# Loading the feed-forward weights later on the odd cores, and adding one residual on VectorE in two halves

## The diff under test

The step at which the weights are loaded becomes part of the plan: 38 on even cores as before, 52 on odd ones. The residual of the last tile but one leaves GpSimd's program; VectorE adds it in two halves of 1024 columns, one after the second and one after the third quarter of the last tile. The store of that tile waits for both halves.

```diff
-W8_AT = 38
...
-         [64, 69, 73, 79, 80, 81], [18, 22, 33, 39], [13, 18]),
+         [64, 69, 73, 79, 80, 81], [18, 22, 33, 39], 38, [13, 18]),
...
-         [75, 86, 88], [25, 29, 33, 39], [13, 26]),
+         [75, 86, 88], [25, 29, 33, 39], 52, [13, 26]),
...
+            w.wait_ge("res_l", 1)
             store_out(sp, w, NQ - 2)
...
-                    if 0 <= i - W8_AT < 4:
-                        load_w8(i - W8_AT)
+                    if 0 <= i - pl.w8_at < 4:
+                        load_w8(i - pl.w8_at)
...
-            j = pl.NQ - 2
-            w.wait_ge("ln4", j + 1)
-            g.tensor_tensor(x1[j % 4][:, :], ffn(pl, j)[:, :], x1[j % 4][:, :], ALU.add
-                            ).then_inc(S["res_ok"], 1)
...
+            x, f = x1[(NQ - 2) % 4], ffn(pl, NQ - 2)
             for n in range(4):
                 tail_part(n)
+                if n in (1, 2):
+                    cols = slice((n - 1) * 1024, n * 1024)
+                    w.wait_ge("ln4", NQ - 1)
+                    v.tensor_tensor(x[:, cols], f[:, cols], x[:, cols], ALU.add
+                                    ).then_inc(S["res_l" if n == 1 else "res_ok"], 1)
```

More of the change, by code:

```diff
@@ L45, in __init__ @@
     def __init__(self, tiles, chunks, queries, jobs, rounds, copies, o_from, splits, combs,
-                 negs, wo_at, bias_at):
+                 negs, wo_at, w8_at, bias_at):
         self.tiles, self.chunks, self.queries, self.jobs = tiles, chunks, queries, jobs
@@ L156, in __init__ @@
         self.misc = {use: n for n, use in enumerate(uses)}
-        self.negs, self.wo_at, self.bias_at = negs, wo_at, bias_at
+        self.negs, self.wo_at, self.w8_at, self.bias_at = negs, wo_at, w8_at, bias_at
         self.bound_order = sorted(range(self.NC), key=lambda c: negs[c])
@@ L279 @@
            "ln2", "x1_ok", "ln3", "am_ok", "sc_ok", "rc_ok", "qt_ok", "qn_ok", "qx0", "qx1",
-           "f_mm", "f_ev", "fb_ok", "ln4", "res_ok", "tl_f", "tl_b", "ln5", "tl_s", "tl_a", "tl_ok",
+           "f_mm", "f_ev", "fb_ok", "ln4", "res_ok", "res_l", "tl_f", "tl_b", "ln5", "tl_s", "tl_a", "tl_ok",
            "out0", "out1", "out2", "out3", "out_l"])
```

## What the kernel has to compute

```python
def _L0_attn_ref(x, Wq, bq, Wk, bk, Wv, bv, Wo, bo):
    q = jnp.einsum('btc,hcd->bhtd', x, Wq) + bq[None, :, None, :]
    ...
    scores = jnp.einsum('bhtd,bhsd->bhts', q, k) * scale
    probs = jax.nn.softmax(scores + causal, axis=-1)
    y = jnp.einsum('bhts,bhsd->bhtd', probs, v)
    return y.transpose(0, 2, 1, 3).reshape(Bn, Tn, H * D) @ Wo + bo

def _L0_ffn_ref(x, weight, w_scale, bias):
    q, in_scale = per_token_quant_int8(x)
    acc = jnp.einsum('bsk,nk->bsn', q, weight, preferred_element_type=jnp.int32)
    out = acc.astype(jnp.float32) * in_scale * w_scale[:, 0] + bias
    return out.astype(jnp.float16)

x = x + _layernorm(_L0_attn_ref(_layernorm(x), ...))
x = x + _layernorm(_L0_ffn_ref(_layernorm(x), ...))
```

## Where the time went without the edit

| what | before |
|---|---|
| time, median of 3 (lowest to highest) | 2134.46 us (2134.2 to 2134.82) |
| the profiled execution's own time | 2134.21 us |
| its span (slowest core, core 3) | 2132.3 us |
| spans of the 8 cores | 2124.4 to 2132.3 us |
| TensorE busy (matmul) | 2056.4 us, 96% |
| ScalarE, VectorE, GpSimd busy | 51%, 44%, 11% |
| chain that ended last | PE 89%, DVE 3%, DMA 3%, ACT 2%, issue 2% |
| core 3: longest wait of TensorE from 1680 us on, for the load of `yj` | 13.5 us |
| core 3: issue of the four weight loads | 1750.6 to 1752.3 us |
| core 0: the same residual on GpSimd, and the slow add on VectorE beside it | 4.52 us, 4.45 us |

### Its profile

The page is one execution under the profiler, slowest core; times in us unless marked ns, Lnnn a source line. Parts: engine busy times, 40 slices in busy tenths (PEclk is TensorE's granted clock), DMA queues, the critical chain, the costliest instruction groups (busy, mean ns, idle before and its releaser), DMA issues.

```text
span 2132.3 us, 34225 instructions; the slowest of 8 cores (2124.4 to 2132.3 us)
## 1 busy us (share of the span) xinstructions
PE 2056.4 (96%) x11084; PEld 922.0 (43%) x11084; DVE 940.2 (44%) x1561; ACT 1091.4 (51%) x1557; POOL 231.9 (11%) x435
## 2 busy tenths in 40 slices
PE   4999999999999999999999999999999997999997
PEld 2455444444444444444444444444444432444443
DVE  4765222121234444443443443444344341677777
ACT  4865000000466666666666666666666675333332
POOL 1100000000010110110110110110110220011112
PEclk9999999999999999999999999999999998999998
DMA  8963421121102201211210220220220643434332
GB/s 265 310 217 124 96 60 50 38 77 40 35 6 44 47 14 37 45 24 27 45 29 22 45 43 8 45 45 6 45 46 5 138 111 147 143 91 116 118 104 85
DMA packets 152037, 159.41 MB, mean 75 GB/s; under 512 B 116784, under 2 KB 133168, under 8 KB 143408
## 3 DMA queue, kind: packets, MB, share of 16 engines
q1 hardware_dynamic: 143216, 119.38, 18.5%
q0 software_dynamic: 8640, 37.75, 8.4%
HBM read 142.43 MB, written 34.08 MB: 83 GB/s over the span
## 4 chain that ended last, share of the span: by engine, by line
PE 89%; DVE 3%; DMA 3%; ACT 2%; issue 2%; SPq 0%; POOL 0%; DVEq 0%; ACTq 0%; POOLq 0%
PE ps L817 28%; PE ps L804 18%; PE ps L852 13%; PE ps L869 12%; PE ps L996 6%; PE ps L980 5%; PE ps L883 4%; PE ps L913 1%; DMA stage<-wv_p 1%; ACT xT L1034 1%; DMA yt_h<-yT 1%; PE tp L784 1%; ACT P L1067 1%; DMA xin<-x_seq 1%; PE ps L833 1%
## 5 line engine op out<-in xcount | busy, mean ns | idle before, releaser
L1067 ACT ACTIVATE P<-ps,negb 128x512 bf16<-128x512 f32 (+2 forms) x1344 | 851.5, 637 | 409.2 <-PE ps L852 389.1
L817 PE MATMUL ps<-xT,wqk 128*128 128x512 bf16 (+1 forms) x2816 | 797.2, 375 | 0.0
L852 PE MATMUL ps<-kq 128*128 128x512 bf16 (+2 forms) x1344 | 479.1, 356 | 10.2 <-ACT P L1067 7.3
L869 PE MATMUL ps<-P,v_sb 128*128 128x512 bf16 (+2 forms) x1344 | 476.7, 355 | 0.0
L804 PE MATMUL ps<-wv,xT 128*128 128x512 bf16 x2048 | 450.5, 380 | 5.6 <-POOL wv L726 4.9
L817 PEld LDWEIGHTS ps<-xT,wqk 128*128 128x128 bf16 x2816 | 275.2, 98 | 265.2 <-issue 2.1
L1233 DVE TENSOR_SCALAR kq<-ps,bqk 128x512 bf16<-128x512 f32 (+1 forms) x176 | 128.5, 730 | 468.0 <-PE ps L817 468.0
L804 PEld LDWEIGHTS ps<-wv,xT 128*128 128x128 bf16 x2048 | 198.7, 98 | 242.5 <-issue 10.2
L852 PEld LDWEIGHTS ps<-kq 128*128 128x128 bf16 x1344 | 131.2, 98 | 222.5 <-issue 104.5
L1218 DVE TENSOR_TENSOR vst<-ps,bvb 128x512 bf16<-128x512 f32 x128 | 88.0, 688 | 273.2 <-PE ps L804 273.2
L869 PEld LDWEIGHTS ps<-P,v_sb 128*128 128x128 bf16 x1344 | 131.5, 98 | 146.1 <-issue 8.8
(11 more groups left out here) (91 smaller groups left out, 1113.5 us busy)
## 6 DMA issues: line engine op xcount, KB each, us to landing
xin<-x_seq SPq DMA_DIRECT2D x31, 1024.0 KB, 8.2
v_g<-vst SPq DMA_DIRECT2D x128, 128.0 KB, 1.8
v_sb<-v_g SPq DMA_DIRECT2D x16, 1024.0 KB, 6.0
x<-x_seq SPq DMA_DIRECT2D x11, 1024.0 KB, 5.0
out<-x SPq DMA_DIRECT2D x10, 1024.0 KB, 3.8
stage<-wv_p SPq DMA_DIRECT2D x8, 1024.0 KB, 12.8
wqk<-wq_p POOLq DMA_DIRECT2D x16, 512.0 KB, 5.2
wqk<-wk_p POOLq DMA_DIRECT2D x16, 512.0 KB, 7.0
```

The source lines that it names most:

```text
L817: mm = pe.matmul(ps[:, JOB + job % 2, 0:n * 128], wqk[p][:, 0 if kind == "q" else 1, kc, :], xt_cols(pl, a, n, kc), start=(kc == 0), stop= ...
L852: pe.matmul(ps[:, S_BANK + s % 2, q0 * 128:n * 128], k_cols(pl, h, kt, 1), q_cols(pl, h, a + q0, n - q0), start=True, stop=True).then_inc( ...
L869: pe.matmul(ps[:, Y_BANK + n % 2, q0 * 128:m], v_sb[h % 2][:, kt, :], P[:, s % RP, q0 * 128:m], start=(v == 0), stop=(v == len(pl.keys[c]) ...
L1067: a.activation(P[:, s % RP, q0 * 128:m], ps[:, S_BANK + s % 2, q0 * 128:m], AF.Exp, bias=negb[:, k:k + 1], scale=SCALE).then_inc(S["exp_ok ...
```

## On the chip

The edit hardly moved the run time (-0.21%).

| | before | after |
|---|---|---|
| time, median | 2134.39 us | 2129.8 us |
| ratio, with its 95% interval | | 0.9979 (0.9971 to 0.9988) |
| the profiled execution's own time | 2134.21 us | 2128.56 us |
| its span, slowest core | 2132.3 us, core 3 | 2126.9 us, core 0 |
| spans of the odd cores in it | 2128.5 to 2132.3 us | 2114.9 to 2115.4 us |

The kernel is 0.21% faster.

The account below looks back on a forecast made before the run. TensorE is busy 96% of the span, so its idle waits, the tail after its last matmul and the last core to end count. 2.2 us (loads) + 1.4 us (tail) = 3.6 us off 2134.46, about 2130.8 us, range 2128.5 to 2132.7.

Parts of the forecast that it names:

- a bound just above 0.17%: Limit of "same" for the whole time; forecast 0.17% lay just inside; chances 0.42 faster, 0.54 same, 0.04 slower.
- the term for the loads: Odd cores' weight loads moved to step 52: 13.5 us off those cores, of which 2.2 us show in the time.
- TensorE of the odd cores loses its 13.5 us wait: At step 52 the attention output's store and the load reading it back finish before the weights start, removing 13.5 us.
- The moved loads do not bring the wait back: Loads moved to step 52 may hit the next chunk's store, but TensorE needs those rows only several tiles' matmuls later.
- Of the odd cores' gain only 2.2 us can show: Even core 0, its load step still 38, ends only 2.2 us before core 3, capping the 13.5 us gain.
- The tail gives about 1.4 us on all cores: After TensorE's last matmul: VectorE's slowed add gets back 3.7 us, the halves add 2.29 us plus overhead; net about 1.4.
- The strongest way to end slower, a wait that returns twice: Moved loads delay the next chunk's store and its dependent loads; the 13.5 us wait comes twice, near 2146.6 us; thought unlikely.

## Review

### Why the prediction was right, and how firm its terms were

The forecast was 2130.8 us, 3.6 us less than before, as the sum of two terms: 2.2 us from loading the weights later on the odd cores, 1.4 us from the residual on VectorE. 2129.8 us were measured, 4.6 us or 0.21% less. The interval of the ratio stands for 2.6 to 6.2 us, so that the 1 us between forecast and result is not clear of noise; on which side of a bound just above 0.17% the kernel lies, the interval does not decide. The mechanism held in each point; the term for the loads was right in kind and rested on thin evidence.

The main cause of the outcome: the time is that of the core that ends last. Before, that was an odd core in 22 of 26 executions, and the last odd core ended at 2132.3 us on average; the later loads took the odd cores 15.2 us down and left the even ones at 2127.6 us on average, so that an even core, at 2129.3 us, became the last. In all 12 executions of the change an even core ends last (2128.2 us against 2115.9 us for the last odd one), and the time is its span and 1.6 us.

- *TensorE of the odd cores loses its 13.5 us wait.* Right. The weights, 8 MB, went out 6 us ahead of a store of 96 KB whose rows the next load needed; the store took 17.59 us behind them and 1.9 us without. With half of the weights ahead the store took 6.63 us and the wait 2.9 us on the same core. The Trainium skill, "DMA: Bandwidth & Descriptors", section "Issuing engines are not separate DMA queues", says that transfers started by different engines end up on the same 16 DMA engines and interleave. The trace agrees with both, from 5 us after the store's issue on: of the store's 400 packets none moved in the first 5 us, 245 in the next 10 us beside 282 of the weights, and 155 as the weights ran out. Interleaving did not let the small store through early: at one packet for one, its 400 packets outlast the 303 that the weights had left by then. The odd cores gained 15.2 us on average and not 13.5: after the wait TensorE ran at 1.2 GHz for 5 us, which by the rows of one core is another 2.5 us. That changed nothing in the time.
- *The moved loads do not bring the wait back.* Right: the store that they now hold up (13.6 us) has its first reader 48 us later, and no odd core waits for such a load after the change.
- *Of the odd cores' gain only 2.2 us can show.* Right in kind. With the later loads alone 3.1 us showed (2134.37 to 2131.22 us), by the interval of that ratio 1.3 to 5.1 us, which holds 2.2. The weak point is that the distance from the last odd to the last even core was read from one execution, core 3 against core 0. Both are a latest of four cores that scatter: with the later loads alone single even cores end anywhere from 2123.0 to 2131.7 us. Over 26 executions of before, the last odd core lay 2.7 us behind the last even one on average, but anywhere from 1.7 us ahead of it to 7.1 us behind it. That the one execution read lay near the mean was luck.
- *The tail gives about 1.4 us on all cores.* Right. From the later loads alone to both changes the time falls by 1.4 us (2131.22 to 2129.82), the even cores by 1.6 us, the odd ones by 1.5. The add of VectorE that ran beside GpSimd's residual fell from 4.43 to 0.69 us, and two halves of 1.21 us came in: 3.74 - 2.42 = 1.3 us. The Trainium skill, "SBUF — State Buffer", section "SBUF: two separate sides", has a rule for it: a GpSimd instruction that reads SBUF and a VectorE instruction with two SBUF inputs take one port pair in turns, each for its whole instruction. The trace agrees: in the kernel before GpSimd's residual ran from 2113.74 to 2118.24 us on core 3, and VectorE's add, begun at 2114.36 us, ended at 2118.79 us, 0.55 us after it. Of the 1.4 us in the time some 0.3 us was in no span: the time lay 1.9 us above the longest span with GpSimd's residual at the end and 1.6 us without. The forecast did not have this, and why it is so was not tried.
- *The strongest way to end slower, a wait that returns twice.* It did not come: no odd core waits for that load after the change.

Where the rest of the odd cores' gain went is also shown: it is slack. With half the weights put back early, the odd cores ended 6.1 us later and the time stayed (2129.57 against 2129.82 us). And what shortens the even cores alone shows at once: when SyncE's jump at the end was moved from the even to the odd cores, the even ones ended 1.7 us earlier, the odd ones 2.3 us later, and the time fell by 1.9 us. What makes single even cores differ by 8 us from one execution to the next was not tried and stays open.

### What to carry to other kernels

Before pricing a gain on some of the cores, set the spans of the others beside it, from as many executions as there are: the time is a maximum over cores that scatter, and one profile shows only one draw of it. Bulk loads that are needed late should be issued after the small store that somebody waits for: here a store of 96 KB behind 8 MB took 17.6 us instead of 1.9 us. A long elementwise instruction of GpSimd beside VectorE instructions with two SBUF inputs can cost VectorE most of its length, here 3.7 of 4.5 us; on VectorE itself the same add took 2.4 us.

### What the runs showed of the hardware

- After a wait of 13.5 us TensorE came back at 1.2 GHz and kept that for about 5 us, so that on this core the wait cost about 16 us; after a wait of 2.9 us it also fell to 1.2 GHz for some 3 us.
- A store of 96 KB in 400 small packets, issued 6 us after 8 MB of loads from another engine, moved none of them for 5 us and then went about one packet for one of theirs (245 beside 282 in 10 us); alone all 400 moved in 2 us.
- At the end of a program that runs one of two branches, the core that jumps over the other one ends about 2 us later: moving SyncE's jump from the even to the odd cores moved their ends by -1.7 and +2.3 us on average, and in one execution the stretch after the last ScalarE instruction by -2.7 and +2.2 us.
- The execution's time lies above the longest span by a nearly fixed amount, 1.9 us with GpSimd's residual at the end (before and with the later loads alone) and 1.6 us without it (all others). Why was not tried.
